# The head of a quantised graph block: x's first tile is loaded between the second and third weight tile and quantised ahead of the weights, and the scalars arrive with the first weight rows

### What is the reference?

```python
# x: 2048 x 512, adj: 2048 x 2048 (sparse values), weight: 512 x 512, all float32
def block(x, adj, adj_scaling_factor, weight, wgt_alpha, act_alpha, act_alpha2):
    h = relu(layernorm(x))
    # layer 1: quantised
    hq = round(min(h / act_alpha, 1) * 15) / 15 * act_alpha
    w = (weight - mean(weight)) / std(weight, ddof=1)
    w = clip(w / wgt_alpha, -1, 1)
    wq = round(abs(w) * 7) / 7 * sign(w) * wgt_alpha
    support = relu(hq @ wq)
    sq = round(min(support / act_alpha2, 1) * 15)             # integers 0 to 15
    x = x + (adj / adj_scaling_factor) @ sq * adj_scaling_factor * act_alpha2 / 15
    # layer 2
    h = relu(layernorm(x))
    s = (adj + adj.T) * 0.5 + eye
    dinv = sum(s, axis=1) ** -0.5
    s = dinv[:, None] * s * dinv[None, :]
    return x + (adj @ s) @ h
```

### What does the change do?

The scalars no longer come by a DMA of ScalarE's queue with a semaphore of its own: the host puts their four columns in front of the first 128 weight rows, and one DMA loads both. The first tile of x is loaded third, between the second and the third weight tile. VectorE takes its moments after those of the second weight tile and quantises it while the weights' averages are on their way; GpSimd finishes its scale and bias before the weights' root, ScalarE normalises it before it subtracts the mean from the weights, and TensorE turns it before the weights are scaled. VectorE then scales, clips and converts the weights in one stretch. ScalarE normalises the second tile ahead of its own half of the weights' conversion and splits the first adjacency tile behind that; the copy of the second turned tile goes from ScalarE to VectorE; the third tile's statistics come after the weights.

```diff
--- before.py
+++ after.py
@@ -54,7 +54,7 @@
 BANKS = 8
 
 
-def quantised_gnn_block(nc, x, adj, adj_t, weight, scalars, x_t, out_t):
+def quantised_gnn_block(nc, x, adj, adj_t, weight, first_rows, x_t, out_t):
     N, D = x.shape
     T = N // P
     KC = D // P
@@ -83,7 +83,10 @@
         stage_a = sb("stage_a", [P, RING, WIDE])
         w_hi = sb("w_hi", [P, 2, WIDE], F32R)
         w_lo = sb("w_lo", [P, 2, WIDE], F32R)
-        wgt = sb("wgt", [P, KC, D])
+
+        par_wgt = sb("par_wgt", [P, 4 + KC * D])
+        par = par_wgt[:, 0:4]
+        wgt = par_wgt[:, 4:].rearrange("p (k d) -> p k d", d=D)
         y0 = sb("y0", [P, 2, D])
         z_full = y0
 
@@ -99,7 +102,6 @@
         two_i = sb("two_i", [P, 3, P])
         mean_w = sb("mean_w", [P, P])
         centre_w = sb("centre_w", [P, P])
-        par = sb("par", [P, 4])
         rec = sb("rec", [P, 4])
         cst = sb("cst", [P, 8])
         wst = sb("wst", [P, KC, 6])
@@ -140,7 +142,7 @@
         t_loaded = [sem(f"t_loaded{i}") for i in range(RING)]
         a_loaded = [sem(f"a_loaded{i}") for i in range(RING)]
         wgt_loaded = [sem(f"wgt_loaded{i}") for i in range(KC)]
-        par_loaded, stored, stored_last = sem("par_loaded"), sem("stored"), sem("stored_last")
+        stored, stored_last = sem("stored"), sem("stored_last")
 
         ident_zero, ident_ready, ones_ready, columns_ready, cst_done = (
             sem(s) for s in ("ident_zero", "ident_ready", "ones_ready", "columns_ready", "cst_done"))
@@ -305,9 +307,15 @@
                     if LAYER[c] < 3:
                         load_a()
 
-            for i in range(KC):
+            def load_weights(i):
                 sp.dma_start(wgt[:, i, :], weight[i * P:(i + 1) * P, :]).then_inc(wgt_loaded[i], 16)
-            for j in range(4):
+
+            sp.dma_start(par_wgt[:, 0:4 + D], first_rows).then_inc(wgt_loaded[0], 16)
+            load_weights(1)
+            load_x(0, 0)
+            load_weights(2)
+            load_weights(3)
+            for j in range(1, 4):
                 load_x(0, j)
             for j in range(4):
                 load_step(0, 0, j)
@@ -462,10 +470,9 @@
                                         ALU.pow).then_inc(norm1_done, 1)
 
             pool.wait_ge(columns_ready, 3)
-            root_x(0, 0)
+            norm_x(0, 0)
             pool.wait_ge(wgt_stat, KC + 3)
             nc.gpsimd.tensor_tensor(wmv[:, 6:7], wmv[:, 5:6], minus_half[:, 0:1], ALU.pow).then_inc(wgt_rstd, 1)
-            bias_x(0, 0)
             for j in range(1, 4):
                 norm_x(0, j)
             with pool.Fori(1, QT) as n:
@@ -655,20 +662,18 @@
                     sum_rows(0, *ahead(n, j, 1))
 
 
-            act.dma_start(par[:], scalars).then_inc(par_loaded, 16)
+            normalise_x(0, 0)
             act.wait_ge(wgt_mean, 1)
             for part in (slice(0, HALF), slice(HALF, KC)):
                 nc.scalar.activation(wgt[:, part, :], wgt[:, part, :], ACT.Identity,
                                      bias=wmv[:, 2:3]).then_inc(wgt_centred_act, 1)
-            normalise_x(0, 0)
-            split_hi(0, 0, 0)
+            copy_turned(0, 0)
+            normalise_x(0, 1)
             act.wait_ge(wgt_clipped, 1)
             nc.scalar.activation(wgt_q[:, :HALF, :], wgt[:, :HALF, :], ACT.Copy, bias=-MAGIC).then_inc(wgt_done_act, 1)
-            copy_turned(0, 0)
-            normalise_x(0, 1)
+            split_hi(0, 0, 0)
             act.wait_ge(cst_done, 5)
             relu_support(0, 0)
-            copy_turned(0, 1)
             normalise_x(0, 2)
             split_hi(0, 0, 1)
             relu_support(0, 1)
@@ -837,7 +842,8 @@
             def copy_turned(n, j):
                 t = 4 * n + j
                 dve.wait_ge(turned_ready, t + 1)
-                dve.wait_ge(support_done, t - 1)
+                if not isinstance(n, int) or t >= 2:
+                    dve.wait_ge(support_done, t - 1)
                 nc.vector.tensor_copy(xq_t[:, j % 2, :, :].rearrange("p c r -> p (c r)"),
                                       turned[:, 0:D]).then_inc(xq_t_ready, 1)
 
@@ -940,55 +946,51 @@
                 nc.vector.tensor_tensor(flat(out), banks_of(u), flat(b), op).then_inc(merged, 1)
 
 
-            for i in range(KC):
+            def weight_stats(i):
                 dve.wait_ge(wgt_loaded[i], 16)
                 nc.vector.bn_stats(wst[:, i, :], wgt[:, i, :]).then_inc(wgt_stat, 1)
-                if i == 0:
-                    dve.wait_ge(par_loaded, 16)
-                    nc.vector.reciprocal(rec[:], par[:]).then_inc(cst_done, 1)
-                    dve.wait_ge(cst_done, 1)
-                    nc.vector.tensor_scalar(cst[:, 0:1], rec[:, 2:3], ACT_LEVELS, None, ALU.mult).then_inc(cst_done, 1)
-                if i == 1:
-                    nc.vector.tensor_scalar(cst[:, 1:2], par[:, 2:3], par[:, 1:2], 1.0 / (ACT_LEVELS * WGT_LEVELS),
-                                            ALU.mult, ALU.mult).then_inc(cst_done, 1)
-                    nc.vector.tensor_scalar(cst[:, 2:3], rec[:, 3:4], ACT_LEVELS, None, ALU.mult).then_inc(cst_done, 1)
-                if i == 2:
-                    nc.vector.tensor_scalar(cst[:, 4:5], rec[:, 1:2], WGT_LEVELS, None, ALU.mult).then_inc(cst_done, 1)
-                    nc.vector.tensor_scalar(cst[:, 5:6], rec[:, 0:1], par[:, 0:1], par[:, 3:4], ALU.mult,
-                                            ALU.mult).then_inc(cst_done, 1)
+
+            weight_stats(0)
+            nc.vector.reciprocal(rec[:], par[:]).then_inc(cst_done, 1)
+            dve.wait_ge(cst_done, 1)
+            nc.vector.tensor_scalar(cst[:, 0:1], rec[:, 2:3], ACT_LEVELS, None, ALU.mult).then_inc(cst_done, 1)
+            weight_stats(1)
+            nc.vector.tensor_scalar(cst[:, 1:2], par[:, 2:3], par[:, 1:2], 1.0 / (ACT_LEVELS * WGT_LEVELS),
+                                    ALU.mult, ALU.mult).then_inc(cst_done, 1)
+            nc.vector.tensor_scalar(cst[:, 2:3], rec[:, 3:4], ACT_LEVELS, None, ALU.mult).then_inc(cst_done, 1)
+            moments_x(0, 0)
+            nc.vector.tensor_scalar(cst[:, 4:5], rec[:, 1:2], WGT_LEVELS, None, ALU.mult).then_inc(cst_done, 1)
+            aggregate_x(0, 0)
+            weight_stats(2)
+            nc.vector.tensor_scalar(cst[:, 5:6], rec[:, 0:1], par[:, 0:1], par[:, 3:4], ALU.mult,
+                                    ALU.mult).then_inc(cst_done, 1)
+            weight_stats(3)
             dve.wait_ge(wgt_stat, KC)
             nc.vector.bn_aggr(wmv[:, 0:2], wst[:]).then_inc(wgt_stat, 1)
-            moments_x(0, 0)
+            moments_x(0, 1)
             dve.wait_ge(wgt_avg, 1)
             nc.vector.scalar_tensor_tensor(out=wmv[:, 4:5], in0=bank[:, 0, 0:1], scalar=bank[:, 0, 0:1],
                                            in1=wmv[:, 1:2], op0=ALU.mult, op1=ALU.add).then_inc(wgt_stat, 1)
-            aggregate_x(0, 0)
             dve.wait_ge(wgt_avg, 2)
             nc.vector.tensor_copy(wmv[:, 2:3], bank[:, 1, 0:1]).then_inc(wgt_mean, 1)
-            moments_x(0, 1)
+            dve.wait_ge(cst_done, 6)
+            clip_x(0, 0)
             dve.wait_ge(wgt_avg, 3)
             nc.vector.tensor_scalar(wmv[:, 5:6], bank[:, 2, 0:1], -D * D / (D * D - 1.0), None,
                                     ALU.mult).then_inc(wgt_stat, 1)
+            round_x(0, 0)
             aggregate_x(0, 1)
-            moments_x(0, 2)
             dve.wait_ge(wgt_rstd, 1)
-            dve.wait_ge(cst_done, 6)
             nc.vector.tensor_tensor(wmv[:, 7:8], wmv[:, 6:7], cst[:, 4:5], ALU.mult).then_inc(wgt_stat, 1)
-            dve.wait_ge(wgt_stat, KC + 4)
-            dve.wait_ge(wgt_centred_act, 1)
-            nc.vector.tensor_scalar(wgt[:, :HALF, :], wgt[:, :HALF, :], wmv[:, 7:8], MAGIC, ALU.mult,
-                                    ALU.add).then_inc(wgt_scaled, 1)
-            dve.wait_ge(wgt_centred_act, 2)
-            nc.vector.tensor_scalar(wgt[:, HALF:, :], wgt[:, HALF:, :], wmv[:, 7:8], MAGIC, ALU.mult,
-                                    ALU.add).then_inc(wgt_scaled, 1)
-            aggregate_x(0, 2)
-            dve.wait_ge(wgt_scaled, 1)
-            nc.vector.tensor_scalar(wgt[:, :HALF, :], wgt[:, :HALF, :], MAGIC + WGT_LEVELS, MAGIC - WGT_LEVELS,
-                                    ALU.min, ALU.max).then_inc(wgt_clipped, 1)
-            quantise_x(0, 0)
-            dve.wait_ge(wgt_scaled, 2)
-            nc.vector.tensor_scalar(wgt[:, HALF:, :], wgt[:, HALF:, :], MAGIC + WGT_LEVELS, MAGIC - WGT_LEVELS,
-                                    ALU.min, ALU.max).then_inc(wgt_clipped, 1)
+            for i, part in enumerate((slice(0, HALF), slice(HALF, KC))):
+                dve.wait_ge(wgt_stat, KC + 4)
+                dve.wait_ge(wgt_centred_act, i + 1)
+                nc.vector.tensor_scalar(wgt[:, part, :], wgt[:, part, :], wmv[:, 7:8], MAGIC, ALU.mult,
+                                        ALU.add).then_inc(wgt_scaled, 1)
+            for i, part in enumerate((slice(0, HALF), slice(HALF, KC))):
```

(24 more changed lines are left out.)

### Where does the old version spend its time?

How to read it: one execution, slowest core, us unless ns; L and a number is a source line. 1 busy time by engine, 2 the same in 40 slices (tenths; PEclk the granted TensorE clock), 3 DMA queues, 4 the chain that set the end, 5 groups by cost and what they waited for, 6 DMA issues and landing times.

```text
span 484.3 us, 6518 instructions
## 1 busy us (share of the span) xinstructions
PE 474.1 (98%) x2111; PEld 377.3 (78%) x2117; DVE 348.6 (72%) x495; ACT 247.0 (51%) x389; POOL 84.9 (18%) x155
## 2 busy tenths in 40 slices
PE   7899999999999999999999999999999999999996
PEld 2466667878778888888888888888888888888885
DVE  6998886557768975665667764539988858757684
ACT  4797776776589555531231222116685333354430
POOL 4545520111510220000000000002600200403400
PEclk9999999999999999999999999999999999999999
DMA  8986568998999456555655566737993797998984
GB/s 273 352 313 254 191 213 256 324 319 270 290 317 312 153 200 213 179 180 198 210 194 173 194 209 200 225 133 181 208 255 118 179 260 241 221 264 205 268 204 168
DMA packets 45687, 110.40 MB, mean 228 GB/s; under 512 B 4192, under 2 KB 6240, under 8 KB 45664
## 3 DMA queue, kind: packets, MB, share of 16 engines
q1 hardware_dynamic: 38848, 97.27, 60.7%
q0 software_dynamic: 6528, 12.58, 14.6%
q10 hardware_dynamic: 288, 0.26, 0.2%
HBM read 105.91 MB, written 4.19 MB: 227 GB/s over the span
## 4 chain that ended last, share of the span: by engine, by line
PE 91%; DMA 4%; DVE 3%; ACT 1%; issue 0%; DVEq 0%; ACTq 0%
PE bank L1381 56%; PE bank L1478 31%; DMA stage_t<-in_adj_t 3%; PE bank L1339 3%; PE bank L1328 1%; DMA wgt<-in_weight 1%; PE bank L1352 1%; ACT w_hi L587 1%; DVE w_lo L853 1%; DVE wst L945 1%; DVE bn L787 1%; DVE xq L814 0%; DVE y L806 0%; DVE wgt L982 0%; DVE wgt_q L993 0%
## 5 line engine op out<-in xcount | busy, mean ns | idle before, releaser
L1381 PE MATMUL bank<-moving,w_hi 128*128 (+1 forms) x762 | 257.1, 392 | 1.0 <-DVE w_lo L853 1.0
L1381 PE MATMUL bank<-moving,w_lo 128*128 (+1 forms) x506 | 197.4, 390 | 0.0
L1381 PEld LDWEIGHTS bank<-moving,w_hi 128*128 128x128 f32 x762 | 143.0, 188 | 34.1 <-issue 2.5
L853 DVE TENSOR_TENSOR w_lo<-stage_t,w_hi 128x640 fp32r<-128x640 f32 (+2 forms) x78 | 78.4, 1005 | 84.4 <-ACT w_hi L587 84.1
L587 ACT ACTIVATE w_hi<-stage_t 128x640 fp32r<-128x640 f32 (+2 forms) x78 | 68.8, 882 | 127.0 <-PE bank L1381 121.7
L1381 PEld LDWEIGHTS bank<-moving,w_lo 128*128 128x128 f32 x506 | 95.1, 188 | 18.6
L1478 PE MATMUL bank<-w_hi,moving 128*128 128x512 f32 x304 | 93.6, 389 | 0.0
L1478 PEld LDWEIGHTS bank<-w_hi,moving 128*128 128x128 f32 x304 | 57.0, 188 | 11.9 <-DVE w_lo L927 0.2
L1478 PE MATMUL bank<-w_lo,moving 128*128 128x512 f32 x152 | 59.1, 389 | 0.0
L1478 PE MATMUL bank<-third_hi,moving 128*128 128x512 f32 x144 | 44.3, 389 | 0.0
L493 POOL DMA_DIRECT2D stage_a<-in_adj_t x8 | 10.8, 1356 | 178.5 <-DMA stage_a<-in_adj_t 154.7
(11 more groups left out here) (128 smaller groups left out, 451.2 us busy)
## 6 DMA issues: line engine op xcount, KB each, us to landing
stage_t<-in_adj_t SPq DMA_DIRECT2D x38, 512.0 KB, 3.8
stage_a<-in_adj SPq DMA_DIRECT2D x30, 512.0 KB, 4.8
stage_a<-in_adj_t SPq DMA_DIRECT2D x28, 512.0 KB, 5.6
stage_t<-in_adj_t SPq DMA_DIRECT2D x32, 320.0 KB, 5.2
stage_a<-in_adj SPq DMA_DIRECT2D x16, 448.0 KB, 5.6
stage_t<-in_adj_t SPq DMA_DIRECT2D x16, 384.0 KB, 4.9
stage_a<-in_adj SPq DMA_DIRECT2D x16, 384.0 KB, 5.0
stage_t<-in_adj_t POOLq DMA_DIRECT2D x12, 512.0 KB, 11.6
```

The source lines that it names most:

```text
L853: nc.vector.tensor_tensor(w_lo[:, j % 2, first:cols], from_transpose(c, n, j)[:, first:cols], w_hi[:, j % 2, first:cols].bitcast(F32), ALU ...
L1381: mm = nc.tensor.matmul(bank[:, t % BANKS, :], w[:, i * P:(i + 1) * P], mov, start=(first and m == 0), stop=(last and m == len(passes) - 1))
```

### How fast was the old version?

| | us |
|---|---|
| time, median of 3 runs | 485.02 (485.00 to 485.13) |
| the profiled execution's own time | 486.04 |
| its span | 484.3 |
| busy TensorE (matmul) | 474.1 (98%) |
| busy VectorE | 348.6 (72%) |
| busy ScalarE | 247.0 (51%) |
| busy GpSimd | 84.9 (18%) |

### Did it help?

Run time went up by 0.67%.

The changed kernel takes 488.19 us (median, 487.19 to 489.88) against 485.01 us (484.85 to 485.34) for the kernel before: ratio 1.0067, 95% interval 1.0054 to 1.0081, or about 3.2 us slower. The forecast was 485.5 us, with a range to 486.3.

What follows compares the result with a forecast made beforehand. The prediction took VectorE's dense first 22 us, up to the second tile's split, as the bound: +0.43 us for the copy, -0.37 idle, +0.4 new waiting, together +0.46, or 485.5 us, range 484.5 to 486.3.

Steps and rivals of the forecast that it cites:

- the head: The first 22 us of the kernel, where the prediction said the change acts; forecast to end 0.46 us later in sum.
- the end moves by what the split of the second adjacency tile moves: Split on VectorE at 20.87, taking 0.93 us; TensorE behind it has no gap, so its shift was claimed to pass through.
- no change by a 0.2% bound: Verdict forecast for the whole kernel at 485.5 us; chances: same 0.6, slower 0.26, faster 0.14.
- The copy that went to VectorE: Copy of the second turned tile, before ScalarE's; claimed to add 0.425 us on VectorE ahead of the split.
- the 0.37 us of idle time ahead of the second support's clip: Idle time in VectorE's queue in the head, claimed as what can be given back: -0.37 us.
- The wait of 0.4 us ahead of that copy: New wait: VectorE reaches its copy at about 15.3, the second tile is turned at about 15.8; some 0.4 us.
- the first product: TensorE's 0.88 us product in the head, claimed to start at about 14.6 because ScalarE normalises the second tile before its weight conversion.
- The weights' last conversion: In the head, before at 13.35; claimed about half a microsecond earlier as the third tile's statistics move behind it, no work saved.
- The clock: Rival from the follow-up runs, without a chance: TensorE idle from 6.92 to 8.36 lowers the granted clock in part of the runs.

### Why was the prediction wrong?

**The main cause of the slower kernel is where two buffers lie, not when anything in the head runs.** The change puts four float columns for the scalars ahead of the weights in one buffer. The large buffers declared behind it move by 32 bytes, among them `third_hi` and `third_lo`, from which the second product reads a third of its moving operands, more than 300 us after the head. Before, all large buffers lay at distances of multiples of 4096 bytes from each other, in step; now these two are out of step with the other buffers that feed the units of the second product. The matmuls on them go from 389 to 395 and 396 ns, and the units from 151.9 to 154.0 us. Moving the two buffers by 32 bytes in the kernel before, with its old head, made it 0.38% slower (0.23% to 0.52%; 487.01 against 485.03 us) with the same 395 and 396 ns. Putting them back in step in the changed kernel, with the new head, took 485.22 us against 484.73: of 0.67% slower, 0.13% (0.04% to 0.22%) was left, and the matmuls took 390 ns. The small buffers behind the two lay in that run where the changed kernel has them, so they are not the cause. With every buffer of the kernel before moved by the same 32 bytes, so that none moved against another, the matmuls took 389 ns and a single run 485.31 us against 484.77.

**The step that failed** is the sentence that the end moves by what the split of the second adjacency tile moves. It treats all behind the head as unchanged because no instruction there is changed. That held for the order of the instructions, but the declaration of a buffer in the diff is also a change to buffers declared after it, and the prediction put that at nothing without a reason; it cost about 2.0 of the 3.2 us. The forecast range, 484.5 to 486.3, had only the head in it.

**What was said of the head was right in sum.** The forecast was 0.46 us later. In the traces the split of the second adjacency tile starts 0.67 us later (21.54 instead of 20.87) and the step behind it 0.57 (22.57 instead of 22.00), and the changed order with the buffers in step costs 0.6 us by the ratio above. So the forecast of no change by a 0.2% bound fits the order of the work alone (0.13%), though the interval reaches just beyond that bound.

**That sum was right by luck in part.** The copy that went to VectorE took 0.42 us (0.425 forecast), and the 0.37 us of idle time ahead of the second support's clip did disappear. The wait of 0.4 us ahead of that copy did not come: the first product started at 14.72 (14.6 forecast), the second tile was turned at 16.00 (15.8 forecast), but VectorE was ready for its copy only at 15.98 instead of 15.3. The weights' last conversion, forecast half a microsecond earlier than 13.35, came at 13.46. In place of the one wait came two that were not forecast, 0.4 us for GpSimd's root of the weights and 0.3 us for the DMA of x's first tile. With these, 0.42 - 0.37 + 0.7 makes about the 0.7 us by which the split is later.

**The clock was a rival, and it is not the main cause.** The new head leaves TensorE idle from 6.92 to 8.36 us, and executions of the changed kernel had a mean granted clock from 1.0 down to 0.992. The 2.0 us of the moved buffers came with the old head and a clock of 0.999 to 1.0. With the buffers in step, filling the idle stretch with idle products (products of no use) kept the clock at 0.998 or more in all 11 executions and left the median (ratio 1.0014 with, 1.0013 without).

A smaller share is not ruled out. The two executions with the lowest clock were the two longest in the changed kernel (489.70 and 489.88 us at 0.992, the others 487.19 to 488.25), in the changed kernel with the weights and all behind them moved by 64 bytes instead of 32 (488.44 and 488.72 at 0.993, the others 486.09 to 487.63) and in the changed kernel with the two buffers in step (486.33 and 486.88 at 0.992, the others 484.46 to 486.18). In the last of these kernels the seven executions at 0.995 or 0.996 have a median of 485.14 us, the three at 0.998 or more 485.22, so a clock of 0.996 cost nothing that shows. None of the executions at 0.992 or 0.993 has a trace, so what is slow in them is not shown. Making such an idle stretch in the kernel before, by 8 idle products at its start instead of 12, is no evidence against it: its longest executions (486.19 to 486.49 us) had a recorded clock of 1.0, but in the one that was profiled TensorE ran idle products at 0.43 us each until 14 us, the pace of the lower clock, and the turning of x's first tile had to wait behind them.

**What stays open.** The measured 0.67% is 0.16% more than the 0.38% of the moved buffers and the 0.13% of the head together; the intervals are wide enough for that (0.09% to 0.15% each way), and no run tells whether it is more than that. Without its two executions at a clock of 0.992 the changed kernel's median is 487.88 us, which would take 0.3 of the 3.2 us away. Nor is it settled what the reads of `third_hi` and `third_lo` meet. It is hardly an access of ScalarE or VectorE: in the changed kernel's trace each of the twelve matmuls of a pass over the two buffers takes, from start to start, the same 230 to 236 ns by its place in the pass, within 1 ns in all 18 passes, and the mean is 233.7 ns for the 122 beside which ScalarE works and 233.5 for the 94 beside which it does not. The first seven matmuls on `w_hi` and `w_lo` behind such a pass are slowed as well (231.9 ns on average); from the eighth on they take 226.7, also while ScalarE or VectorE reads or writes the two buffers. So the lost time follows TensorE's own order of reads; whether the weight loads from `moving` are what they meet, no run tells.

### What carries over to other kernels?

Read the declarations in a diff as part of the schedule: a buffer that grows by a few columns moves what is declared behind it, and matmuls hundreds of microseconds away can take another time. Declare an odd-sized buffer behind those that TensorE streams, as the run with the two buffers back in step did, so that they keep their distances to each other (here multiples of 4096 bytes; with the two buffers 64 or 128 bytes off the matmuls stayed slow, and distances between that and 4096 were not tried). When a time changes by more than the touched stretch can give, compare the mean duration of each group of instructions that was not touched before looking for another wait.

### What did the runs show of the hardware?

- A 512-column float32 matmul took 389 ns while its moving buffer lay in step with the others. With `third_hi` and `third_lo` out of step with the other large buffers it took 395 to 396 ns at 32 bytes, 394 and 392 at 64, 394 at 128; with every buffer moved by 32 bytes together it took 389, at the same start addresses as in the changed kernel. The start address by itself did not matter, the offset to other buffers did. The runs at 128 bytes and with every buffer moved are single ones; each is read from the durations of its 216 matmuls on the two buffers. The Trainium skill, "SBUF — State Buffer", section "Specifications (TRN2)", gives lines of 16 bytes and a penalty for each crossing to a new line; all these shifts are whole lines and the rows contiguous, so by it none should have cost anything, and the measurement decides. The same page, section "Terms", says that TensorE and ScalarE each have ports of their own; the trace agrees in that the slow matmuls were as slow beside ScalarE's work (233.7 ns from start to start) as without it (233.5), and no run here shows which access they met.
- Idle products took 0.43 us each in a stretch whose rows gave the granted clock as 1.00 (9.49 to 14.21 us in the kernel before with 8 instead of 12 idle products at the start), the same as in a stretch with 0.50. In the kernel before and in the changed one the first idle products start 0.43 us apart too, from 2.96 to 5.5 us, in rows at 1.00. In these traces the pace of equal matmuls in the first microseconds tells the level (1.2 or 2.4 GHz), the row does not.
